# Moving the self and residual products of a graph layer into its edge attention, and joining the residual, norm and gate stages

### What is the reference?

```python
# _L1_gnn_ref(h = xn, ...)
h_s = h @ W_self.T
z = h @ W_func.T
e = leaky_relu(concat([z[src], z[dst], w]) @ W_att.T)        # slope 0.01
m = segment_max(e, dst); e_exp = exp(e - m[dst])
agg = segment_sum(e_exp / denom[dst] * z[src], dst)
h_new = where(deg > 0, h_s + agg, h)
gnn = h + relu(h_new)
# second layer
x = x + gnn + mix(xn)        # mix's last product and its bias bout
hn = layernorm(x)
x = x + experts(hn)          # logits = hn @ gate_w + gate_b; the best 2 of 16
```

### What was edited?

In the order of the diff below: the banks, `v_e1`, `a_e1`, `t1_scores`, the new helpers, and the functions that stand in place of `p_c1`, `t_c1`, `v_c1` and of the bias added on GpSimd. The products with `wsm` are made within the edge attention, one tile in every second batch from batch 2 on, in bank 3; the scores turn over in banks 0 to 2. ScalarE copies the self half to `hs0` or to a part of `xnT` that is no longer needed, and VectorE adds the other half to `X`; five tiles at a time VectorE also adds the bias and `XN`. The order of a turn changes: VectorE takes the maximum of batch b behind the probabilities of batch b-1 and the mask of b+1; ScalarE makes the exponentials of b-1 ahead of the masked scores of b. The two stages behind the attention, and the barrier between them, are replaced by one: while ScalarE makes the normed rows of five tiles (before: VectorE), VectorE combines the next five. Rows without an edge are chosen with one predicated copy.

```diff
         def scores(b, pair):
-            return psum[2 * (b % 2) + pair][0:R, :]
+            return psum[(2 * b + pair) % 3][0:R, :]
+        def own(n):
+            return psum[3][0:R, :]
+        def h_self(n):
+            if n == 0:
+                return hs0[:, :].rearrange("p (h c) -> p h c", h=2)
+            return xnT[0:R, :, (n - 1) * 128:n * 128]
+        def own_tile(b):
+            return (b - 2) // 2 if b >= 2 and b % 2 == 0 and (b - 2) // 2 < NT else None
...
-                if b < NB1:
-                    v1_max(v, b)
                 if 1 <= b <= NB1:
                     v1_prob(v, b - 1)
                 if b + 1 < NB1:
                     v1_far(v, b + 1)
+                if b < NB1:
+                    v1_max(v, b)
+                if own_tile(b - 1) is not None:
+                    v1_own(v, own_tile(b - 1))
+                if b % 10 == 6 and b // 10 < NT // U5:
+                    v.drain()
+                    v1_same(v, b // 10)
+                    v.drain()
...
             for b in range(NB1 + 1):
+                if b >= 1:
+                    a1_exp(a, b - 1)
                 if b < NB1:
                     a1_scores(a, b)
                 if b >= 1:
-                    a1_exp(a, b - 1)
                     a1_turned(a, b - 1)
+                if own_tile(b) is not None:
+                    a1_own(a, own_tile(b))
...
-                if b >= 2:
-                    t.wait_ge(S("e1_exp"), 2 * (b - 2) + pair + 1)
+                if 2 * b + pair >= 3:
+                    t.wait_ge(S("e1_exp"), 2 * b + pair - 2)
...
+        def t1_own(t, n):        # t_e1: behind t1_sum(t, b - 1, 0)
+            if n >= 1:
+                t.wait_ge(S("c1_d"), n)
+            for h in range(2):
+                k = t.matmul(own(n), xnT[:, h, n * R:(n + 1) * R], wsm[:, h, :], start=(h == 0), stop=(h == 1))
+            k.then_inc(S("c1_p"), 1)
+        def a1_own(a, n):
+            a.wait_ge(S("c1_p"), n + 1)
+            a.copy(h_self(n), own(n)[:, 0:D].rearrange("p (h c) -> p h c", h=2)).then_inc(S("c1_h"), 1)
+        def v1_own(v, n):
+            v.wait_ge(S("c1_h"), n + 1)
+            v.tensor_tensor(X[:, n, :], X[:, n, :], own(n)[:, D:2 * D], ALU.add).then_inc(S("c1_d"), 1)
+        def v1_same(v, i):
+            x5 = X[:, i * U5:(i + 1) * U5, :]
+            v.tensor_tensor(x5, x5, boutb[0:R, :].unsqueeze(1).broadcast_to([R, U5, D]), ALU.add)
+            v.drain()
+            v.tensor_tensor(x5, x5, XN[:, i * U5:(i + 1) * U5, :], ALU.add)
...
+        def v_gate1(v):
+            def combined(i):
+                five = slice(i * U5, (i + 1) * U5)
                 for u in range(U5):
+                    n = i * U5 + u
+                    v.scalar_tensor_tensor(hn[:, u, :]..., AGG[:, n, :]..., rden[:, n:n + 1],
+                                           h_self(n), ALU.mult, ALU.add)
+                v.drain()
+                v.copy_predicated(hn[:, :, :], alone[:, five].unsqueeze(2).broadcast_to([R, U5, D]), XN[:, five, :])
+                v.drain()
+                v.scalar_tensor_tensor(X[:, five, :], hn[:, :, :], 0.0, X[:, five, :], ALU.max, ALU.add)
+                v.drain()
+            def scales(i):       # rn = 1 / sd, nm = -mean * rn
...
+            combined(0)
+            v_stats(v, 0)
+            for i in range(turns):
+                if i + 1 < turns:
+                    combined(i + 1)
+                scales(i)
+                if i + 1 < turns:
+                    v_stats(v, i + 1)
+                if i >= 1:
+                    logits(i - 1)
+            logits(turns - 1)
+        def a_gate1(a):
+            for i in range(NT // U5):
+                a_sqrt(a, b0, i)
+                if i >= 1:
+                    turned(i - 1)
+                a.wait_ge(S("x_nm"), i + 1)
                 for u in range(U5):
+                    n = i * U5 + u
+                    a.activation(XN[:, n, :], X[:, n, :], ACT.Identity, bias=nm[:, i % 2, u:u + 1],
+                                 scale=rn[:, i % 2, u:u + 1]).then_inc(S("x_xs"), 1)
+            turned(NT // U5 - 1)
```

More of the change, by code:

```diff
@@ L205, in gps_kernel @@
         blk_new = sb("blk_new", [R, G1])
-        has = sb("has", [R, NT])
+        hs0 = sb("hs0", [R, D])
         g1c = sb("g1c", [128, 2])
@@ L225, in gps_kernel @@
         barriers = {}
-        MIXED0, ROUTED0, MIXED1, SUMMED1, ADDED1, ROUTED1 = 1, 4, 7, 8, 9, 10
+        MIXED0, ROUTED0, MIXED1, ROUTED1 = 1, 4, 7, 9
         def barrier(eng, key):
@@ L1920, in t_e1 @@
                     t1_sum(t, b - 1, 0)
+                if own_tile(b) is not None:
+                    t1_own(t, own_tile(b))
         c = Carver(SCR)
@@ L2066, in gps_kernel @@
         c = Carver(SCR)
-        c(U5, D)
-        xT1 = c(U5, 2, R)
+        c.at = norm_end
         hn = c(U5, D, rows=R)
         rden = c(NT, rows=R)
[L2071 to L2075, removed]
-                for u in range(U5):
-                    p.wait_ge(S("c1_p"), freed(i, u, U5))
-                    p.sem_inc(S("holds_waits"), 1)
-                    p.tensor_copy(xT1[:, u, :, :], xnT[:, :, ds((i * U5 + u) * R, R)]).then_inc(S("c1_x"), 1)
@@ L2081, in t_c1 @@
[L2081 to L2096, removed]
+        alone = c(NT, rows=R, dt=I32)
@@ new lines, in gps_kernel, with logits @@
+        rn = c(2, U5, rows=R)
+        nm = c(2, U5, rows=R)
+        def v_gate1(v):
+            b0 = BEFORE["g1"]
+            def combined(i):
+                five = slice(i * U5, (i + 1) * U5)
+                for u in range(U5):
+                    n = i * U5 + u
+                    v.scalar_tensor_tensor(hn[:, u, :].rearrange("p (h c) -> p h c", h=2),
+                                           AGG[:, n, :].rearrange("p (h c) -> p h c", h=2), rden[:, n:n + 1],
+                                           h_self(n), ALU.mult, ALU.add)
[5 more added lines that the diff above has]
+            def scales(i):
+                v.wait_ge(S("x_sd"), b0 + i + 1)
+                v.reciprocal(rn[:, i % 2, :], sd[:, :])
+                v.drain()
+                v.scalar_tensor_tensor(nm[:, i % 2, :], mv[:, :, 0], -1.0, rn[:, i % 2, :], ALU.mult, ALU.mult)
+                v.drain().then_inc(S("x_nm"), 1)
+            def logits(i):
+                v.wait_ge(S("g_lgp"), (GATE["g1"] + i + 1) * U5)
+                v.tensor_tensor(LG[:, i * U5:(i + 1) * U5, 0:X1],
+                                g_ps(i)[0:R, 0:U5 * X1].rearrange("p (a b) -> p a b", a=U5),
+                                gb1[0:R, 0:X1].unsqueeze(1).broadcast_to([R, U5, X1]), ALU.add
+                                ).then_inc(S("g_lg"), 1)
+            v.tensor_scalar(alone[:, :], den, 0.0, None, ALU.is_le)
+            v.tensor_scalar(rden[:, :], den, 1e-30, None, ALU.max)
@@ L2097, in v_c1 @@
             v.drain()
             v.reciprocal(rden[:, :], rden[:, :])
-            v.tensor_scalar(hasn[:, :], has[:, :], -1.0, 1.0, ALU.mult, ALU.add)
             v.drain()
-            with v.Fori(0, NT // U5) as i:
-                tiles5 = ds(i * U5, U5)
-                x5, xn5, agg5 = X[:, tiles5, :], XN[:, tiles5, :], AGG[:, tiles5, :]
-                for u in range(U5):
[L2105 to L2121, removed]
@@ new lines, in v_gate1, with turned @@
+            turns = NT // U5
+            combined(0)
[10 more added lines that the diff above has]
+        def a_gate1(a):
+            b0 = BEFORE["g1"]
+            def turned(i):
+                for u in range(U5):
+                    a_turned(a, b0, i, u, lambda: a.wait_ge(S("g_lgp"), (GATE["g1"] + i - 1) * U5 + u + 1))
+            for i in range(NT // U5):
[3 more added lines that the diff above has]
+                a.wait_ge(S("x_nm"), i + 1)
+                for u in range(U5):
+                    n = i * U5 + u
+                    a.activation(XN[:, n, :], X[:, n, :], ACT.Identity, bias=nm[:, i % 2, u:u + 1],
+                                 scale=rn[:, i % 2, u:u + 1]).then_inc(S("x_xs"), 1)
+            turned(NT // U5 - 1)
@@ L2214, in _ @@
             barrier(s, "sp")
-            barrier(s, "sp")
             s_biases(s)
@@ L2269, in _ @@
             p_edges1(p)
-            p.tensor_tensor(X[:, :, :], X[:, :, :], bc(boutb[0:R, :]), ALU.add).then_inc(S("bout_added"), 1)
-            p_passed(p, SUMMED1)
-            p_c1(p)
             p_passed(p, ROUTED1)
@@ L2358, in _ @@
             barrier(v, "dve")
-            v_c1(v)
-            barrier(v, "dve")
-            v_gate(v, "g1", gb1, X1)
+            v_gate1(v)
             v.drain()
@@ L2394, in _ @@
             barrier(a, "act")
-            barrier(a, "act")
-            a_gate(a, "g1")
+            a_gate1(a)
             a_choose(a, "g1", X1, K1)
@@ L2444, in _ @@
             barrier(t, "pe")
-            t_c1(t)
-            barrier(t, "pe")
             t_gate(t, "g1", gw1, X1)
```

### What does the profiler show before the change?

The page is one execution under the profiler, slowest core; times in us unless marked ns, Lnnn a source line. Parts: engine busy times, 40 slices in busy tenths (PEclk is TensorE's granted clock), DMA queues, the critical chain, the costliest instruction groups (busy, mean ns, idle before and its releaser), DMA issues. The chain is left out here.

```text
span 2908.6 us, 30363 instructions
## 1 busy us (share of the span) xinstructions
PE 1927.3 (66%) x8147; PEld 1483.3 (51%) x8147; DVE 1369.4 (47%) x2945; ACT 896.5 (31%) x2465; POOL 1921.2 (66%) x1882
## 2 busy tenths in 40 slices
PE   1588990078776556359991995767777756689960
PEld 0356770066664334347771553555555542678860
DVE  7644660057654443540006443666666658601118
ACT  0233330022232221212120443666666630133320
POOL 3777777777777777876777777777777741044430
PEclk7788995568786767559995897888888878589985
DMA  4110000154443333132321002333334440189962
GB/s 155 28 29 3 2 2 1 43 156 139 131 139 100 102 98 71 25 103 91 104 84 52 22 22 72 101 104 104 102 102 102 96 36 36 38 298 325 328 232 108
DMA packets 120067, 282.60 MB, mean 97 GB/s; under 512 B 49686, under 2 KB 61821, under 8 KB 110447
## 3 DMA queue, kind: packets, MB, share of 16 engines
q0 software_dynamic: 75328, 138.94, 19.1%
q1 hardware_dynamic: 43288, 135.52, 13.6%
q10 hardware_dynamic: 1300, 6.40, 0.5%
HBM read 246.60 MB, written 34.13 MB: 97 GB/s over the span
## 5 line engine op out<-in xcount | busy, mean ns | idle before, releaser
L811 POOL DMA_INDIRECT slot<-rec,place x782 | 817.9, 1046 | 278.6 <-issue 236.5
L1754 POOL DMA_INDIRECT SCR<-tab,slots x440 | 437.9, 995 | 139.9 <-issue 120.3
L846 POOL DMA_INDIRECT SCR<-tab,slots x416 | 440.0, 1058 | 131.7 <-issue 91.1
L878 PE MATMUL bank<-SCR 128*125 128x256 f32 x832 | 304.4, 530 | 314.3 <-DMA SCR<-tab,slots 284.6
L878 PEld LDWEIGHTS bank<-SCR 128*125 128x125 f32 x832 | 209.4, 265 | 399.0 <-issue 282.1
L894 DVE TENSOR_TENSOR AGG<-AGG,bank 125x256 f32 x416 | 175.3, 421 | 266.3 <-PE bank L878 241.7
L1907 PE MATMUL bank<-SCR,WD 128*125 128x258 f32 x880 | 266.0, 460 | 19.1 <-DVE AGG L1809 18.8
L866 ACT ACTIVATE SCR<-SCR,slots 128x125 f32<-128x125 bf16 x416 | 126.0, 386 | 371.6 <-DVE SCR L854 371.5
L1907 PEld LDWEIGHTS bank<-SCR,WD 128*125 128x125 f32 x880 | 193.7, 233 | 80.8 <-issue 31.2
L1895 PE MATMUL bank<-ident,WD 125*128 125x125 f32 x440 | 99.8, 398 | 167.7 <-DVE WD L1800 167.7
L1809 DVE SCALAR_TENSOR_TENSOR AGG<-AGG,SCR,bank 125x258 f32 x220 | 106.2, 483 | 181.3 <-PE bank L1907 178.8
(11 more groups left out here) (332 smaller groups left out, 3810.7 us busy)
## 6 DMA issues: line engine op xcount, KB each, us to landing
SCR<-in_L_ffn_w SPq DMA_DIRECT2D x80, 1024.0 KB, 7.8
SCR<-tab,slots POOLq DMA_INDIRECT x856, 2.8
slot<-rec,place POOLq DMA_INDIRECT x782
XN<-in_edge_attr SPq DMA_DIRECT2D x48, 256.0 KB, 3.1
hrow<-XN SPq DMA_DIRECT2D x10, 625.0 KB
SCR<-yt ACTq DMA_DIRECT2D x10, 625.0 KB
tab<-SCR SPq DMA_DIRECT2D x25, 126.0 KB
X<-in_x SPq DMA_DIRECT2D x1, 3125.0 KB
```

The costliest lines, as they stand in the source:

```text
L811: p.indirect_dma_start(table, bass.IndirectOffsetOnAxis(ap=place[0:lanes, c:c + 1], axis=0), rec[0:lanes, c, :], None).then_inc(S(f"sent{q ...
L846: p.indirect_dma_start(g0[:, u, :], None, tab0, bass.IndirectOffsetOnAxis(ap=slots_[:, t, 1:2].bitcast(I32), axis=0)).then_inc(S(f"rows_in ...
L878: t.matmul(psum[2 + n % 4][0:R, 0:D], sel[:, n % RING0, :], g0[:, n % RING0, :], start=True, stop=True).then_inc(S("e0_sum"), 1)
L1754: p.indirect_dma_start(g1[:, t % (RING1 * TB), :], None, tab1, bass.IndirectOffsetOnAxis(ap=slots_[:, t, 1:2].bitcast(I32), axis=0)).then_ ...
```

### How fast was the old version?

| | us |
|---|---|
| median of the runs | 2918.75 |
| the profiled execution: its time / its span | 2910.32 / 2908.6 |
| TensorE busy (weight loads beside it) | 1927.3 (1483.3) |
| GpSimd busy | 1921.2 |
| VectorE busy | 1369.4 |
| ScalarE busy | 896.5 |
| mean granted TensorE clock | 0.790 |
| edge attention, first gather to last addition | 1775.2 to 2392.9 |
| residual stage on VectorE | 2393.3 to 2461.4 |
| norm and logits of the second gate | 2461.7 to 2501.4 |

### Faster or slower?

Faster: a run takes 2.4% less time than it did.

The kernel after takes 2846.91 us (median of 4 runs, 2845.55 to 2852.45) where the kernel before took 2918.68 us beside it: a ratio of 0.9762, with a 95% interval of 0.9746 to 0.9777, or 72 us less. The forecast was 2837 us, with a range of 2822 to 2858.

A forecast was written before the change was run, and what follows sets the result against it. The span ends on stages in series, with the edge attention nearly bound by GpSimd's gathers. Gains of 25 us (attention), 55 us (stages behind) and 2 us (barrier) sum to 82 us, giving 2837 us, range 2822 to 2858.

The forecast's parts named there:

- 25 us in the attention: Edge attention: bias moved to VectorE, three score banks and the earlier maximum turn end it near 2368 us, 25 us gained.
- 55 us in the stages behind it: Residual and gate stages behind the attention: 108 us in series become one pipeline of 53 us, 55 us gained.
- 2 us of barrier: Stages behind the attention: about 2 us of barrier gained, besides the 55 us from the pipeline.
- 8.4 us for five tiles: Merged stage behind the attention: VectorE sets the pace at 8.4 us per five tiles, 42 us for five turns.
- 9 us for the last five tiles: End of the merged stage: the last turn's rows, turns and logits on ScalarE and TensorE add 9 us.
- GpSimd's gathers nearly bound the attention, so a shorter turn wins little per batch: Edge attention loop: gathers take 10.4 us per batch of eight, accumulation 10.8, so shorter turns can win little per batch.
- About 12 us is a tiny VectorE operation held up by the bias on GpSimd: Attention's 45 us lag: about 12 is a VectorE operation taking 12.26 us instead of 0.17 during GpSimd's 13.66 us bias addition.
- the stage should end some 19 us after the last gather landed, near 2368 us: End of the edge attention: some 19 us after the last gather landed, near 2368 us, 25 us gained.
- The way to a slower end: Attention's new order makes a turn 12.5 us instead of 10.8, costing 94 us: 2944 us; slower by over 0.2% had 0.03.

### Why was the forecast right on the whole, and 10 us short?

The forecast was faster, 2837 us, by 25 us in the attention, 55 us in the stages behind it and 2 us of barrier; it was 2846.91 us (ratio 0.9762, 0.9746 to 0.9777). That it came within 10 us is in part luck: the traces of before and after are 64 us apart, 18 less than the forecast's 82, and the other 8 of the timed 72 us lie between the timed runs of before and its profiled execution.

- **The main cause of the gain: the two stages behind the attention took 53.1 us less, 55.3 instead of 108.4, and most of that because work had left them.** The forecast had 53 us instead of 108, a saving of 55. With the combination of all tiles put in front of the norm again, and the normed rows back on VectorE, they took 67.4 us and the kernel was some 12 to 16 us slower than after (ratio 0.9817 against 0.9762). In that kernel the residual part took 27.7 us, against 68.4 before, and the norm and logits 39.7 against 40.0. So about 41 of the 53 us come from the products, copies, additions, full passes and the barrier that left the residual part or were cut there, and about 12 from the overlap and the move of the normed rows to ScalarE together.
- **The pace within it was right, the tail was not.** The forecast had VectorE at 8.4 us for five tiles; the reciprocals of turns 1 to 4 start at 2396.3, 2404.4, 2412.6 and 2421.2 us, 8.1 to 8.6 apart, and VectorE had its last scales at 2424.9 us, 42 us behind the last accumulation, where the forecast had 42 and 2 for the start. It had 9 us for the last five tiles after that. It was 13: the last logits ended at 2437.9 us, since TensorE made the 20 logit products of the turn before (4.2 us) first. The further 2 us of barrier have no place: the 108 and 55 us hold all from the last accumulation to the last logits, and behind these the kernels differ by 0.6 us.
- **"GpSimd's gathers nearly bound the attention, so a shorter turn wins little per batch": right.** From 1900 to 2300 us GpSimd makes 309 gathers before and 308 after. The new order of a turn alone, in the kernel before, gave 6 us (ratio 0.9979, 0.9969 to 0.9988). The forecast's own figures for the gap, 10.8 us a batch for the accumulation against 10.4 for the gathers, were a misreading: the 10.8 spreads the late end over all batches. Up to 2339.1 us the accumulations of the kernel before came 10.4 us a batch too, so the loop had no lag per batch to make up.
- **"About 12 us is a tiny VectorE operation held up by the bias on GpSimd": right, and it is as much as the whole gain of the attention (10.4 us).** An addition of 8 elements per partition started at 2348.25 us and took 12.26 us while GpSimd added the bias for 13.66 us; both ended at 2360.5 us. With only the bias moved into VectorE's slack the kernel before became 12 us faster (ratio 0.9958, 0.9942 to 0.9975), and its attention ended at 2381.8 us, that of the kernel after at 2382.6. With the new order alone, where the bias is still on GpSimd, the same operation took 13.21 us. The Trainium skill says in its page "VectorE: DVE Perf Modes", section "Two Vector instructions with no wait between them", that of two inputs in SBUF the second is read through an interface that is shared with GpSimd. The addition of 8 elements has two such inputs, and the two ends at 2360.5 us agree with it; that the interface is the cause no run shows.
- **The step that failed: "the stage should end some 19 us after the last gather landed, near 2368 us".** The 19 us were right (2362.9 to 2382.6 is 19.7), the landing was not. The forecast put it 2.8 us behind the last issue, the median; the score operation that waits for it started 15.5 us behind that issue. So the lag behind the last issue, 47.2 us before (the forecast had 45), became 35.2 us and not 22, and the attention gained 10.4 us and not 25. The last 28 of the 440 gathers have no edge and all read one row. That is worth some 11 us: with other rows in those 28 gathers the longest landing fell from 13.1 to 4.6 us, the lag to 22.3 us, and the kernel after from a ratio of 0.9762 to 0.9725 (0.9709 to 0.9741). The late landings stood in the kernel before, too: a median of 2.8 us up to 2320 us, of 11.2 us in the next 15 us, and behind 2335 us this:

```profile
DMA to landing us min/median/max: 13.2/14.9/16.0
```

- **The way to a slower end, a turn of 12.5 us in the new order, did not come; a slow turn belongs to the old order.** With the products in the loop and the old order the long turns were mostly 14.3 to 14.9 us and the others 9.8 to 11.7, and the kernel took 2949.28 us (ratio 1.0127). In the new order the exponentials of b-1 come ahead of the masked scores of b, and VectorE makes the probabilities of b-1 without waiting for the scores of b; TensorE waited 28 us for exponentials where it waited 119 us in the old order. So the reordering gives 6 us alone, and some 106 us once the products and added passes are inside. Three banks alone cost nothing (ratio 1.0004, 0.9990 to 1.0018).

What stays open: 8 of the 72 us, between the timed runs of before and its profiled execution. The old order was not taken apart into the cost of the products and of the ten added passes (five of the bias, five of the normed rows). The long turns, 25 of 54, come every second batch as the products do, and one more comes at each pair of added passes; the five passes of the bias alone, in the kernel before, were made up in the next turn.

### What carries over to other kernels?

Before work is hidden in a loop that another engine paces, ask what waits for what from one turn to the next: free time on every engine is not enough. Here 25 products of 1.9 us each and ten added passes cost next to nothing in one order of the turn and some 106 us in another, with the same instructions. And when two stages are merged, ask first how much of the gain is work that leaves them: here it was 41 of 53 us. When a stage ends with a transfer, look at the landing times of its last transfers by stretch and not at their median, padding first: gathers that read nothing of use still queue, here at the very end of the stage.

### What did the runs show of the hardware?

- In the 40 us from 2310 us on, where most gathers name one row of the table 128 times, they move 79 GB/s with the DMA engines 0.85 busy; with other rows of the same size it is 103 GB/s at 0.41. With the one row a batch of eight takes 13 to 14 us instead of 10.3.
- TensorE's granted clock over the same 400 us of the attention (1900 to 2300 us) was 0.83 before and 0.94 after, with 281 and 306 us busy. With the new order alone it was 0.88 with 286 us busy, with the old order and the products 0.81 with 270. A share of 0.94 lies near the upper of its two levels (2.4 GHz). The products with the gathered rows fell from a mean of 460 to 423 ns. So from 2200 to 2300 us TensorE was busy only 6.4 us longer (70.2 to 76.6), though the products moved in take 1.9 us each, every second batch.
- From 1900 to 2100 us (some 19 batches) 5 gathers before and 11 after took over 1.3 instead of 0.95 us to issue. In the kernel before, from 1900 to 2300 us, 43 of the 48 gathers that had VectorE's mask operation beside them took over 1.05 us, and none of the 261 others did. No run changed this, so the cause is not shown. One such place in the kernel after, the two engines' rows in order of time (start us, duration us):

```profile
2115.86 0.95 POOL L1768 DMA_INDIRECT SCR<-tab,slots  x1 [0.30 <-issue]
...
2116.51 1.20 DVE L1776 TENSOR_TENSOR SCR<-iota,slots 128x1000 bf16<-128x1000 f32 x1
...
2117.12 1.41 POOL L1768 DMA_INDIRECT SCR<-tab,slots  x1 [0.30 <-issue]
...
2118.84 0.95 POOL L1768 DMA_INDIRECT SCR<-tab,slots  x1 [0.31 <-issue]
```
